# A decoder block's last attention loop also makes its own layer norm and the routing of the expert layer behind it

**Profiler page.** How to read it: one execution, slowest core, us unless ns; L and a number is a source line. 1 busy time by engine, 2 the same in 40 slices (tenths; PEclk the granted TensorE clock), 3 DMA queues, 4 the chain that set the end, 5 groups by cost and what they waited for, 6 DMA issues and landing times. The chain is left out here.

```text
span 1886.8 us, 31711 instructions
## 1 busy us (share of the span) xinstructions
PE 1496.2 (79%) x10754; PEld 1115.1 (59%) x10754; DVE 1270.1 (67%) x4929; ACT 1057.2 (56%) x2527; POOL 666.8 (35%) x784
## 2 busy tenths in 40 slices
PE   6759999999999999876416951699999999541595
PEld 5636767676767667565316941466666666331595
DVE  7637777777777776574733538699989999574252
ACT  6547676767677676421102410599999999410241
POOL 3325555545454545310563651000000000056365
PEclk9969999999999999988657975599999999865798
DMA  3350000000000000001113531000000000101252
GB/s 110 105 114 1 1 1 1 1 1 2 1 1 2 1 1 1 1 13 45 34 52 73 118 46 33 1 2 1 2 1 1 2 1 1 46 31 54 66 121 30
DMA packets 75647, 52.86 MB, mean 28 GB/s; under 512 B 6424, under 2 KB 69658, under 8 KB 75488
## 3 DMA queue, kind: packets, MB, share of 16 engines
q1 hardware_dynamic: 59184, 40.03, 7.6%
q0 software_dynamic: 15616, 10.23, 3.9%
q10 hardware_dynamic: 688, 0.59, 0.1%
HBM read 28.25 MB, written 26.26 MB: 29 GB/s over the span
## 5 line engine op out<-in xcount | busy, mean ns | idle before, releaser
L819 POOL TENSOR_TENSOR a0prob<-a0prob,a0inv 128x512 f32<-128x512 f32 (+3 forms) x512 | 349.8, 720 | 331.1 <-DVE a0inv L1025 331.1
L969 ACT ACTIVATE a0prob<-a0prob,a0nm 128x512 f32<-128x512 f32 (+3 forms) x512 | 281.7, 553 | 35.2 <-DVE a0nm L1018 35.0
L1441 ACT ACTIVATE a1prob<-a1prob,a1nm 128x384 f32<-128x384 f32 (+3 forms) x512 | 251.4, 554 | 7.7 <-DVE a1nm L1529 6.1
L1529 DVE CUSTOM_DVE_ANT_0 a1prob<-a1ps,a1bias 128x256 f32<-128x256 f32 (+3 forms) x512 | 227.9, 485 | 31.7 <-issue 31.7
L1018 DVE CUSTOM_DVE_ANT_0 a0prob<-a0ps,a0bias 128x512 f32<-128x512 f32 (+3 forms) x512 | 231.2, 482 | 1.1 <-issue 1.0
L1295 PE MATMUL a1pt<-ident,a1prob 128*128 128x128 f32 x1280 | 190.2, 283 | 20.4 <-DVE a1PT L1538 19.2
L863 PE MATMUL a0pt<-ident,a0prob 128*128 128x128 f32 x1280 | 180.6, 280 | 5.2 <-POOL a0prob L819 4.4
L1295 PEld LDWEIGHTS a1pt<-ident,a1prob 128*128 128x128 f32 x1280 | 142.7, 142 | 59.4 <-DVE a1PT L1538 35.2
L863 PEld LDWEIGHTS a0pt<-ident,a0prob 128*128 128x128 f32 x1280 | 140.6, 141 | 48.9 <-POOL a0prob L819 18.1
L1665 POOL MEMSET m2wg<- 128x128 f32 x1 | 0.2, 204 | 461.3 <-POOLq L72 461.3
L871 PE MATMUL a0pm<-a0PT,a0V 128*64 128x512 f32 (+3 forms) x1024 | 158.0, 445 | 0.0
(11 more groups left out here) (391 smaller groups left out, 3471.8 us busy)
## 6 DMA issues: line engine op xcount, KB each, us to landing
m1w<-in_W SPq DMA_DIRECT2D x24, 256.0 KB, 3.6
m2w<-in_W SPq DMA_DIRECT2D x24, 256.0 KB, 3.7
slots<-blank SPq DMA_DIRECT2D x16, 330.0 KB, 7.1
m1in<-slots SPq DMA_DIRECT2D x8, 330.0 KB, 3.3
m2in<-slots SPq DMA_DIRECT2D x8, 330.0 KB, 3.3
skew<-a0rows SPq DMA_DIRECT2D x1, 2056.0 KB, 8.7
a0bias<-skew SPq DMA_DIRECT2D x1, 2048.0 KB, 8.5
summed<-x SPq DMA_DIRECT2D x1, 2048.0 KB, 8.9
```

Source lines behind the costliest of these rows:

```text
L819: c = nc.gpsimd.tensor_tensor(s, s, inv[n % 2][a][:, i:i + 1].broadcast_to([P, (i + 1) * P]), ALU.mult)
L969: nc.scalar.activation(s, s, ACT.Exp, bias=negmax[n % 2][a][:, i:i + 1], scale=-1.0, accum_out=total[n % 2][a][:, i:i + 1]).then_inc(exp_o ...
L1441: nc.scalar.activation(s, s, ACT.Exp, bias=negmax[n % 2][a][:, i:i + 1], scale=-1.0).then_inc(exp_ok, 1)
L1529: nc.vector.tensor_tensor_reduce(out=prob[n % 2][a][:, START[i]:START[i] + w], in0=bank[:, at:at + w], in1=bias[:, n % G4 * G4 + a, S - w: ...
```

**Timings so far.**

| | us |
|---|---|
| median of 3 runs (1885.0 to 1889.15) | 1888.25 |
| the profiled execution's own time | 1888.55 |
| its span in the trace | 1886.8 |
| a1 before its loop (1124 to 1189) | 65 |
| a1 loop (1189 to 1631) and its tail (to 1637) | 442 + 6 |
| m2 routing and transfers (1637 to 1760) | 123 |
| m2 experts (1760 to the end) | 127 |

**Reference program.**

```python
x = x + 0.5 * _L0_ffn_ref(_layernorm(x), ...)
x = x + _L0_attn_ref(_layernorm(x), ...)            # "a0": 16 heads of 64
x = x + 0.5 * _L0_ffn_ref(_layernorm(x), ...)
x = x + 0.5 * _L1_ffn_ref(_layernorm(x), ...)       # "m1": experts
x = x + _L1_attn_ref(_layernorm(x), ...)            # "a1": 16 heads of 8, causal, ALiBi bias
x = x + 0.5 * _L1_ffn_ref(_layernorm(x), ...)       # "m2": experts, same weights as m1

# inside _L1_ffn_ref: 8 experts, top 2, capacity = 640 tokens of an expert
gate_logits = xt @ Wg + bg
top_v, top_i = jax.lax.top_k(gate_logits, TOPK)
expert_label = jax.nn.one_hot(top_i, E).sum(axis=1)
seq = jnp.cumsum(expert_label, axis=0) * expert_label      # rank of the token in its expert
valid = (seq > 0) & (seq <= capacity)
# rows go to slot e * capacity + seq - 1; each expert: silu(d @ W1) * (d @ W2) @ W3
# back to the tokens, weighted by softmax(top_v)
```

**Modification.** The norm of a1, which was finished for all tokens before the loop, is now made for batch 0 at the start of the loop and for batch b + 1 inside batch b. VectorE makes the statistics, GpSimd the rest (`scale`, `normalise`, the split into `XTh` and `XTl`, the addition of the projection's bias row to `x`), TensorE transposes and ScalarE copies. A new `router` does m2's work batch by batch in the same loop: batch b's rows are final in the third step of batch b + 1, are normalised and transposed there, and get logits, choice, ranks, addresses and eight transfers in batch b + 2. VectorE picks the top 2 in seven parts between its maxima (14 instructions), GpSimd counts, works out addresses (17 small instructions, each waiting for the one before) and sends; ranks are one accumulation of two matmuls on TensorE, with running totals on GpSimd. In the loop TensorE's new products go to `pm` too, with waits for `lg_ok`, `seq_ok` and `xf_ok` before its next use. What of batches 6 and 7 is left comes after the loop. The store of `x` into the output goes batch by batch, and the experts' block starts when GpSimd has issued all transfers, so the weight loads come behind those. One wait (`left_ok`) ahead of a DMA in a0's preparation is gone as well. Lines that are only "..." are left out.

```diff
-        def narrow_attention(tag, scale, w_kqv, b_dup, v_bias, p_full, p_bias, pick, slope, sums):
+        def narrow_attention(tag, scale, w_kqv, b_dup, v_bias, p_full, p_bias, pick, slope, sums, route_on):
...
+                x_in = sems(ctx, f"{tag}x", *[f"x{b}" for b in range(B)])
+                norm = row_norm(ctx, f"{tag}n")
+                row = sbuf(ctx, f"{tag}row", [P, C])
+                XF = sbuf(ctx, f"{tag}XF", [P, S])
+                XI = XF[:].rearrange("p (j c) -> p j c", c=C)
...
-                            for q in range(4):
-                                sp.dma_start(x[:, 8 * q:8 * q + 8, :], rows[:, 8 * q:8 * q + 8, :]).then_inc(x_in[q], 16)
+                            sp.dma_start(x[:, 0:4, :], rows[:, 0:4, :]).then_inc(x_in[0], 16)
                             sp.dma_start(rel[:], slope.broadcast_to([P, H])).then_inc(w_in, 16)
...
                             sp.dma_start(row[:], p_bias.broadcast_to([P, C])).then_inc(w_in, 16)
+                            route_on.load(sp)
+                            for b in range(1, B):
+                                sp.dma_start(x[:, 4 * b:4 * b + 4, :], rows[:, 4 * b:4 * b + 4, :]).then_inc(x_in[b], 16)
...
-                            for g in range(GROUPS):
-                                ln.turn(pe, g, g % 2)
...
+                            dve.wait_ge(x_in[0], 16)
+                            norm.stats(dve, 0)
                             dve.wait_ge(w_in, 7 * 16)
...
 
-                            def piece(q):
-
-                                ln.newton(dve, q)
-                                for g in (2 * q, 2 * q + 1):
-                                    ln.normalise(dve, g, g % 2)
-                                for g in (2 * q, 2 * q + 1):
-                                    dve.wait_ge(ln.xn_ok, g + 1)
-                                    r = x[:, g * 4:g * 4 + 4, :]
-                                    nc.vector.tensor_tensor(r, r, row[:].unsqueeze(1).broadcast_to([P, 4, C]),
-                                                            ALU.add).then_inc(row_ok, 1)
-                                    ln.low(dve, g, g % 2)
-
-                            for q in range(4):
-                                ln.start(dve, q)
-                                if q > 0:
-                                    piece(q - 1)
-                            piece(3)
-
                         @block.gpsimd
                         def _(pool):
...
                                            allow_small_or_imprecise_dtypes=True).then_inc(b_ok, 1)
-                            for q in range(3):
-                                ln.power(pool, q)
+                            norm.scale(pool, 0)
...
+                        for b in range(B):
+                            sp.wait_ge(x_ok, b + 1)
+                            route_on.keep(sp, b)
+
+                    @block.gpsimd
+                    def _(pool):
+                        def rows_in(b):
+
+                            if b > 0:
+                                norm.scale(pool, b)
+                                pool.wait_ge(xlo_ok, b)
+                            for j in range(QT):
+                                norm.normalise(b, j, XI[:, j, :]).then_inc(xi_ok, 1)
+                            pool.wait_ge(xi_ok, QT * b + QT)
+                            r = x[:, b * QT:(b + 1) * QT, :]
+                            nc.gpsimd.tensor_tensor(r, r, row[:].unsqueeze(1).broadcast_to([P, QT, C]), ALU.add).then_inc(row_ok, 1)
+
+                        def split(b):
+
+                            cols = slice(b * S, b * S + S)
+                            pool.wait_ge(xf_ok, b + 1)
+                            nc.gpsimd.tensor_copy(XTh[:, cols], XF[:]).then_inc(xhi_ok, 1)
+                            pool.wait_ge(xhi_ok, b + 1)
+                            nc.gpsimd.tensor_tensor(XTl[:, cols], XF[:], XTh[:, cols].bitcast(F), ALU.subtract).then_inc(xlo_ok, 1)
+
+                        rows_in(0)
+                        split(0)
+                        for b in range(B):
+                            if b >= 2:
+                                route_on.count(pool, b - 2)
+                            if b + 1 < B:
+                                rows_in(b + 1)
+                            if b >= 2:
+                                route_on.address(pool, b - 2)
+                            if b + 1 < B:
+                                split(b + 1)
+                            if b >= 2:
+                                route_on.send(pool, b - 2)
+                            if b >= 1:
+                                route_on.rows(pool, b - 1)
+                        for b in (B - 2, B - 1):
+                            if b == B - 1:
+                                route_on.rows(pool, b)
+                            route_on.count(pool, b)
+                            route_on.address(pool, b)
+                            route_on.send(pool, b)
+
                     @block.tensor
                     def _(pe):
+                        def turn_in(b):
+                            pe.wait_ge(xi_ok, QT * b + QT)
+                            for j in range(QT):
+                                t = nc.tensor.transpose(pm[:, j * P:(j + 1) * P], XI[:, j, :], ident[:])
+                            t.then_inc(tin_ok, 1)
+
                         def project(n, i):
 
...
                             y.then_inc(y_ok, 1)
 
...
+                            if n % G4 == 3 and n > G4:
+                                pe.wait_ge(x_ok, n // G4)
+                            if n % G4 == 0 and n > G4:
+                                pe.wait_ge(route_on.xo_ok, n // G4 - 1)
+                            if n % G4 == 0 and n > G4:
+                                route_on.logits(pe, n // G4 - 2, pm)
+                            elif n % G4 == 1 and n > 2 * G4:
+                                route_on.ranks(pe, n // G4 - 2, pm)
+                            elif n % G4 == 2 and n // G4 + 1 < B:
+                                turn_in(n // G4 + 1)
+                            if m >= 0:
                                 pe.wait_ge(exp_ok, exp_no(m, (0, 1), (1, 1), (2, 1), (3, 1)))
                                 if m > 0:
                                     pe.wait_ge(td_ok, dve_no(m - 1, 3, 2))
                                 turn(m, 1, 0)
                                 pe.wait_ge(td_ok, dve_no(m, 0, 1))
                                 turn(m, 0, 2)
...
-                                pe.wait_ge(x_ok, n // G4)
+                            if n % G4 == 0 and n > G4:
+                                pe.wait_ge(route_on.lg_ok, n // G4 - 1)
+                            elif n % G4 == 1 and n > 2 * G4:
+                                pe.wait_ge(route_on.seq_ok, n // G4 - 1)
+                            elif n % G4 == 2 and n // G4 + 1 < B:
...
+                                if (n + 1) % G4 == 0:
+                                    pe.wait_ge(xlo_ok, (n + 1) // G4 + 1)
...
+                            elif n % G4 == 3 and n > G4:
+                                route_on.turn(pe, n // G4 - 1, pm)
+                        route_on.turn(pe, B - 1, pm)
+                        route_on.logits(pe, B - 1, ps[1])
+                        route_on.ranks(pe, B - 1, ps[2])
 
                     @block.scalar
...
+                            act.wait_ge(tin_ok, b + 1)
+                            if b > 0:
+                                act.wait_ge(xlo_ok, b)
+                            nc.scalar.activation(XF[:], pm[:], ACT.Copy).then_inc(xf_ok, 1)
+
+                        take_in(0)
                         low(0, 0)
                         low(0, 1)
...
+                            dve.wait_ge(row_ok, b + 1)
...
+                            if n % G4 == 0 and n > G4:
+                                route_on.biased(dve, n // G4 - 2, pm)
...
+                            if n % G4 == 0 and n > G4:
+                                route_on.choose(dve, n // G4 - 2, 0)
...
                                 maximum(n, 2, 2)
                                 maximum(n, 0, 3)
-                            if n % G4 == 2 and n > G4:
+                            if n % G4 == 0 and n // G4 + 1 < B:
+                                dve.wait_ge(x_in[n // G4 + 1], 16)
+                                norm.stats(dve, n // G4 + 1)
+                            elif n % G4 == 1 and n > 2 * G4:
+                                route_on.weights(dve, n // G4 - 2)
+                            elif n % G4 == 2 and n > G4:
                                 add(n // G4 - 1)
+                                dve.wait_ge(x_ok, n // G4)
+                                route_on.stats(dve, n // G4 - 1)
                         divide(QUADS - 1)
                         add(B - 1)
+                        dve.wait_ge(x_ok, B)
+                        route_on.stats(dve, B - 1)
+                        route_on.weights(dve, B - 2)
```

(227 more changed lines are left out.)

117 lines of the change are left out of this document (100 added, 17 removed).

**Predicted.** The prediction took the second attention's loop as bound by no single engine, with TensorE, ScalarE and VectorE chained through shared banks. It summed 1888 - 27 (ahead) - 65 (behind) + 55 (loop) = 1851 us, 1822 to 1882 in 8 of 10 cases.

**Effect.** The changed kernel takes 1813.15 us (median of four, 1812.26 to 1819.33) against 1888.45 before.

A forecast was written before the change was run, and what follows sets the result against it.

The forecast's parts named there:

- That the work moves from two nearly empty stretches into a full loop: Second attention: work leaves the 65 us ahead (27 gained) and 123 us behind (65 gained) for the loop (55 longer).
- The chain behind the loop: Behind the second attention's loop: only batches 6 and 7 left, one chain near 58 us in place of 123, 65 gained.
- The end: End of the chain behind the loop: landing 2 us, then about 5 because weight loads no longer hide behind transfers.
- The first step that failed: Second attention's loop: VectorE gets some 50 us more work, little of it hidden in 58 us idle; loop 55 longer.
- TensorE's three stops at `pm`: Second attention's loop: TensorE gets about 3 us a batch and three handovers of `pm`, within the loop's 55 us growth.
- The second step that failed: First attention: the sum 1888 - 27 - 65 + 55 holds no term for it; forecast difference there 0.
- The way to be slower: Loop: `pm` handovers stall TensorE for GpSimd's rows, late behind 10 us transfers; loop grows 105, about 1901 us; slower 0.09.

**Why the prediction was wrong.**

**The measured outcome.** The kernel became 75.3 us faster. The main cause is what stands behind the second attention's loop: from the last addition to `x` to the first transpose of the second expert layer it took 126.8 us before and takes 64.9 now, because six of eight batches have been normalised, gated, ranked and sent while the loop ran. Ahead of the loop 30.2 us are gone, since only one batch's norm stands there. One dropped wait in the first attention's preparation gives another 12 to 13. The loop, which became 29.7 us longer, gives back a part of all this. By runs: with that wait dropped alone the kernel took 1875.2 us, against 1887.3 before; with the norm moved into the loop as well and the routing still behind it 1854.1; with the routing in the loop too 1813.2.

**That the work moves from two nearly empty stretches into a full loop** held. Ahead of the loop 27 us were forecast and 30.2 measured, behind it 65 and 61.9. One reading of the stretches was wrong: not every engine was mostly waiting in them, since VectorE was busy 48.3 of the 65 us ahead of the loop, and GpSimd 70.6 of the 123 behind it.

**The chain behind the loop** was right in its order and nearly in its terms. GpSimd takes 6.6 us for the addresses of batch 6 (1623.45 to 1630.06), 10.0 for its eight transfers, 5.5 for the norm of batch 7, then after the choice 5.3 for the addresses and again 10.0 for the transfers. The forecast's terms add up to 54.5 us, not to 58, and 64.9 were measured. The end was sized too low, at 7 us: from the last transfer's end (1671.95) to the first expert's transpose (1687.72) it is 15.8 us, where it was 4.4 before. 7.0 of it pass before SyncE issues the first weight load, 3 more until it issues the first read of rows, behind six weight loads; before, those loads were issued some 20 us ahead of the last transfer's end. TensorE's timeline of the changed kernel behind the loop shows how few of its instructions are left there:

```profile
1646.57 1.09 PE L1832 MATMUL a1pm<-ident,m2rows 128*128 128x128 f32 x4 [23.43 <-POOL m2rows L1756]
...
1654.46 0.64 PE L1926 MATMUL a1ps<-m2LAB,m2upto 128*128 128x32 f32 x2 [4.25 <-POOL m2CUM L1921]
...
1687.72 1.33 PE L2294 MATMUL m2pt<-ident,m2in 128*128 128x128 f32 x5 [32.20 <-DMA m2in<-slots]
```

**The first step that failed: "VectorE has only 58 us of idle time there, in waits of under a microsecond, so I expect little of it to be hidden", and with it 55 us for the loop.** It was 29.7, and the 25 us between are two thirds of the 38 by which the forecast missed. Three things were wrong. First, the work was sized too large: VectorE was busy 32.5 us more in the loop (417.3 in place of 384.8), not 50, because I added up record lengths. 248 more records take 32.5 us, 0.13 each; four statistics of 0.28 follow one another 0.20 apart. The Trainium skill, page "VectorE: DVE Perf Modes", section "The DRAIN you can't avoid", has the next instruction wait until the pipe is empty and adds that one that is not held starts earlier; these records, which overlap by 0.07 us, agree with the latter.

Second, how much of it hides was read from the total of idle time and not from the places. Between the last instruction of a step and the first maximum of the next, VectorE waited 0.55 to 1.54 us in the kernel before. The norm's statistics stand where the wait was 1.54: with the norm alone in the loop these steps kept their length (13.87 and 13.07 us), and with these 9 us of work taken out of the changed kernel's loop it shrank by 1.6 us only. The router's statistics stand where the wait was 0.55: the first maximum comes 0.89 us later there. The choice of the top 2 stands between maxima, where VectorE had 0.34 us of pauses, and costs 0.90 us a batch.

Third, TensorE's three stops at `pm` had no price of their own in the sum. TensorE writes products to the bank, another engine copies or adds, and only then comes the next product. With the norm alone in the loop, the seven steps in which TensorE transposes and waits for the copy were 1.12 us longer each, 7.8 us of a growth of 7.9. In the changed kernel the stops and the products ahead of them are 1.16, 0.94 and 0.68 us of the 4.8 us by which a batch of four steps grew. TensorE stands idle 17 us in these stops and VectorE waits 16.7 us behind them, and so VectorE's idle time in the loop fell only from 61.5 to 58.7 us although it works 32.5 us more. So the loop grew by both, the stops for about three fifths of it and VectorE's work for most of the rest. This split is read from the timelines; runs tested the norm's part of it, and no run took the router's parts out one by one.

**The second step that failed: the sum has no term for the first attention.** The diff drops one wait ahead of the bias DMA, and the prediction left it out, without saying so. It is 12.6 us in the trace and 12.2 by the run with that edit alone. The wait itself held one DMA 27 us; what made it dear is that it stood in SyncE's queue ahead of sixteen stores of 330 KB and two more, whose issue ended at 111.5 us, and that GpSimd waited 13.6 us for the bias ahead of other work. The trace shows both delays. The attention's first product started at 114.28 us, 2.8 behind SyncE's last issue and 8.6 behind VectorE's last instruction of the preparation; now it starts at 100.89, 2.7 behind VectorE's last. GpSimd's delay had moved that last instruction by 7.5 us, and SyncE's queue held the end for the 5.8 beyond it.

**The way to be slower** (late rows on GpSimd stall TensorE) did not come: GpSimd is busy 169.6 of 476 us and waits itself, and of TensorE's waits in the loop none of note is for it.

**What to carry to other kernels.**

In a loop in which engines hand each other a bank, price an addition by the handover it makes, and by the place it stands in: the stop until the bank is free again, plus what does not fit into the wait at that very place. An engine's total of idle time says little: here 9 us of VectorE's work could go in or out where the wait was 1.54 us for 1.6 us of loop, and the same kind of work where it was 0.55 us held up the step by 0.89 of its 1.44 us. To find such places, follow one instruction that comes once a step. Read every hunk of a diff for a queue it frees; a wait in the engine that issues DMAs holds all that stands behind it.

**What was not expected of the hardware.**

TensorE's clock is part of the price of a stop. With eight extra statistics (1.64 us) at a step's end the loop grew by 50.4 us for 22.9 us of work; the granted clock was 0.90 in it in place of 0.97, at one place it fell from 1.00 to 0.50 (1.2 in place of 2.4 GHz) behind a wait of 2.25 us, and for the same instructions TensorE was 31.3 us longer busy (460.3 in place of 429.0). It fell about twice in each batch. With half as many at a time the loop grew by 28.0 us, at 0.93, and the clock fell less often. The Trainium skill, page "TensorE: Matmul & The Clock Gate", section "HAM oscillation — how this bites in real kernels", tells of a loop whose waits put the clock back to its cold state in every round; the run with eight agrees, with waits for another engine in place of a DMA. The changed kernel itself lost the clock once in its loop, and that step took 15.76 us in place of 14.20.

GpSimd normalises a tile of 128x128 in 0.78 us (median of 32), VectorE did it in 0.34; a batch's factor by a power of four elements takes it 1.06 us. None of it is in the way inside the loop. Fourteen transposes in a row on TensorE, with records of 0.27 us, are 0.11 us apart, so that record lengths overstate a load there as well, by more than two.
